# Weight loads cut into quarters and two more adding scatters moved to the tail, in a fused graph layer with routed experts

**Profiler page.** One profiled execution on the slowest core, in us unless ns is written; L12 is line 12 of the kernel. 1 busy time (PEld: TensorE's weight loads), 2 busy tenths in 40 slices (PEclk: granted clock), 3 DMA queues, 4 the chain that ended last, 5 costly groups with the idle time before them and its releaser, 6 DMA issues. The chain is left out here.

```text
span 753.3 us, 15904 instructions
## 1 busy us (share of the span) xinstructions
PE 672.4 (89%) x4820; PEld 633.4 (84%) x4820; DVE 474.8 (63%) x2570; ACT 247.5 (33%) x750; POOL 518.6 (69%) x524
## 2 busy tenths in 40 slices
PE   0486999999998999998998999999999998999990
PEld 0376899999988999988998899989899998899990
DVE  7987867775685576557557656856655675776110
ACT  3842133333332242332324223323332332344340
POOL 7777777777777777777777777777777775422222
PEclk9999899999999999999999999999999999999995
DMA  9899875677667566756756766676676667576631
GB/s 293 291 349 335 295 244 172 197 232 218 190 182 247 166 200 229 234 175 184 245 169 193 237 219 191 181 252 209 209 248 197 210 186 211 159 215 213 181 87 24
DMA packets 59082, 159.49 MB, mean 212 GB/s; under 512 B 10928, under 2 KB 36784, under 8 KB 50928
## 3 DMA queue, kind: packets, MB, share of 16 engines
q1 hardware_dynamic: 29856, 93.17, 36.2%
q0 software_dynamic: 29136, 65.23, 31.6%
HBM read 136.80 MB, written 21.56 MB: 210 GB/s over the span
## 5 line engine op out<-in xcount | busy, mean ns | idle before, releaser
L348 POOL DMA_INDIRECT G<-tab,idx x368 | 353.4, 960 | 113.8 <-issue 111.2
L942 ACT ACTIVATE hid_t<-ps_h,wx 128x128 f32<-128x128 f32 x440 | 125.5, 368 | 335.9 <-PE ps_h L1166 335.9
L1091 PE MATMUL ps_agg<-S,G 128*128 128x128 f32 x1568 | 199.1, 285 | 20.5 <-DMA G<-tab,idx 17.0
L1091 PEld LDWEIGHTS ps_agg<-S,G 128*128 128x128 f32 x1568 | 190.2, 200 | 24.9 <-DMA G<-tab,idx 20.9
L1166 PE MATMUL ps_h<-xe_t,wx 128*128 128x128 f32 x1760 | 207.2, 276 | 0.1
L1166 PEld LDWEIGHTS ps_h<-xe_t,wx 128*128 128x128 f32 x1760 | 203.5, 192 | 2.8 <-issue 1.1
L1183 PE MATMUL ps_o<-w_sb,hid_t 128*128 x880 | 199.5, 380 | 0.2
L1183 PEld LDWEIGHTS ps_o<-w_sb,hid_t 128*128 128x128 f32 x880 | 163.2, 191 | 21.2 <-issue 1.3
L546 DVE TENSOR_SCALAR S<-iota_f,rel,wgt_sb 128x128 f32<-128x128 f32 x392 | 123.7, 362 | 0.0
L403 POOL DMA_INDIRECT out<-y,y_idx x50 | 80.6, 1613 | 61.4 <-DMA out<-xs,y_idx 19.2
L788 DVE TENSOR_TENSOR y<-ps_o,wx 128x256 f32<-128x256 f32 x50 | 21.2, 425 | 122.1 <-PE ps_o L1183 122.0
(11 more groups left out here) (130 smaller groups left out, 609.5 us busy)
## 6 DMA issues: line engine op xcount, KB each, us to landing
wx<-W1x SPq DMA_DIRECT2D x55, 1158.0 KB, 5.8
w_sb<-W SPq DMA_DIRECT2D x8, 1024.0 KB, 15.9
xe<-buckets SPq DMA_DIRECT2D x55, 129.0 KB
G<-tab,idx POOLq DMA_INDIRECT x368
xs<-x SPq DMA_DIRECT2D x5, 640.0 KB, 10.6
tab<-wx SPq DMA_DIRECT2D x5, 640.0 KB, 7.1
out<-xs SPq DMA_DIRECT2D x25, 128.0 KB
buckets<-pad SPq DMA_DIRECT2D x8, 129.0 KB, 16.9
```

The source lines that it names most:

```text
L348: pool.indirect_dma_start(out=to, out_offset=None, in_=rows, in_offset=bass.IndirectOffsetOnAxis(ap=at, axis=0)).then_inc(done, 16)
L942: act.activation(hid_t[:, (k * KH + j) * P:(k * KH + j + 1) * P], ps_h[:, j // 4, j % 4 * P:(j % 4 + 1) * P], ACT.Gelu, bias=wx[:, w * WX ...
L1091: last = pe.matmul(ps_agg[:, g % 2, d * P:(d + 1) * P], G[:, s * D + d * P:s * D + (d + 1) * P], S[:, s * P:(s + 1) * P], start=(k == 0 an ...
```

**Old kernel.**

- median of 3 runs: 757.8 us (755.85 to 758.63)
- profiled execution, its own time: 754.88 us
- its span in the trace: 753.3 us
- TensorE busy, granted clock: 672.4 us (89%), 0.976
- GpSimd busy: 518.6 us (69%)
- TensorE waiting for gathered rows: 17.0 us
- packets of all DMA queues: 59082, 159.49 MB
- one weight load: 1158 KB, 5.8 us from issue to landing

**Reference program.**

```python
def gnn(xn, src, dst, w, w_nbr, w_own, bias):     # xn is the layer norm of x, 3125 x 256
    agg = segment_sum(w[:, None] * (xn @ w_nbr)[src], dst, 3125)
    return agg + xn @ w_own + bias
x = x + gnn(...)
xn = layernorm(x)
top_p, top_idx = top_k(softmax(xt @ Wr + br), 2)  # xt is layernorm(x): the routing sees the normed rows
xe = xn * ln_g[e] + ln_b[e]
y  = gelu(xe @ W1[e] + b1[e]) @ W2[e] + b2[e]
x  = x + sum over the two chosen experts of weight * y
```

**Modification.** Every load of `wx`, and every load of one expert's part of `w2_sb`, is made as four DMAs of a quarter of the columns each, and the waits count four times as many increments. Tiles 13 and 17 join `LATE`: their rows are kept in `xs` and their adding scatters issued after those of 21 and 25.

```diff
+    PIECES = 4
-    LATE = [FIRST - 7, FIRST - 5, 21, 25, 29]
+    LATE = [FIRST - 7, FIRST - 5, 21, 25, 29, 13, 17]
     ADDS = ([a for a in range(FIRST - 3) if a not in LATE] + TAIL + list(range(FIRST, FIRST + 4))
-            + [LATE[2], FIRST + 4, LATE[3], FIRST + 5, LATE[4]] + list(range(FIRST + 6, MT)))
+            + [LATE[2], LATE[5], FIRST + 4, LATE[3], LATE[6], FIRST + 5, LATE[4]] + list(range(FIRST + 6, MT)))
...
-                sp.dma_start(wx[:, a % NW * WX:(a % NW + 1) * WX], W1x[ds(e * P, P), :]).then_inc(w_in[a % NW], 16)
+                for k in range(PIECES):
+                    lo, hi = k * WX // PIECES, (k + 1) * WX // PIECES
+                    sp.dma_start(wx[:, a % NW * WX + lo:a % NW * WX + hi], W1x[ds(e * P, P), lo:hi]
+                                 ).then_inc(w_in[a % NW], 16)
...
             def out_weights(e):
-                sp.dma_start(w2_sb[:, e * KH * D:(e + 1) * KH * D], W2[:, e * KH * D:(e + 1) * KH * D]
-                             ).then_inc(w2_in, 16)
+                for k in range(PIECES):
+                    lo, hi = e * KH * D + k * KH * D // PIECES, e * KH * D + (k + 1) * KH * D // PIECES
+                    sp.dma_start(w2_sb[:, lo:hi], W2[:, lo:hi]).then_inc(w2_in, 16)
...
-                act.wait_ge(w_in[w], 16 * (a // NW + 1))
+                act.wait_ge(w_in[w], 16 * PIECES * (a // NW + 1))
...
-                pe.wait_ge(w_in[w], 16 * (a // NW + 1))
+                pe.wait_ge(w_in[w], 16 * PIECES * (a // NW + 1))
...
-                    pe.wait_ge(w2_in, 16 * E)
+                    pe.wait_ge(w2_in, 16 * PIECES * E)
```

**Effect.** Run time went up by 1.3%.

The changed kernel takes 768.3 us (median of 4 runs, 766.4 to 769.4) against 757.8 us in the same session: the ratio is 1.0132, with a 95% interval of 1.0109 to 1.0155. It is slower. The profiled execution has a span of 767.8 us against 753.3 us, 14.5 us more; the profiled execution before (754.88 us) was faster than its other runs and that of the changed kernel (769.43 us) the slowest of its four, so this is more than the 10.5 us of the medians.

What follows compares the result with a forecast made beforehand. GpSimd was taken to pace the body and the serial chain of adding scatters the end: chain ending at 742 against 744.16, 2 us saved, perhaps a microsecond or two more from gather latency; forecast 754.5 us, 748 to 761.

Steps and rivals of the forecast that it cites:

- the chain of adding scatters sets the end, with 13 steps instead of 11: Kernel's end: serial adding scatters, each waiting for the one before; starting at 674.6, ending at 742 against 744.16 us.
- quarter-size rows shorten a step beside the loads from 7.0 to 5.5 us: Chain under weight loads: scatters' small packets get through sooner, 5.5 us a step; 7.5 such steps up to about 716 us.
- The premise, that a load sharing the DMA engines stretches the step: Chain in the tail: steps take 7.0 us while weights load, 4.7 after the last load; both seem to share DMA engines.
- two instructions that start together: Chain in the tail: a weight load issued almost together with a scatter, both seeming to share the DMA engines in large packets.
- GpSimd paces the body, so that 3.9 us come back and everything later moves with it: Body until about 640 us: taking out two adding scatters of 1.63 + 0.30 us gives about 3.9 us; TensorE's later work follows.
- the predicted 674.6: Start of the end chain after the change, in us; before, the scatter at 678.52 started when its data were there.
- the quarters cost nothing in the slack of a tile: Weight loads: extra issues on SyncE (4 x 0.33 us) and thinner packets lie in the load's slack of a tile.
- The rival that the prediction named: End chain: step stays 7.0 us under load, chain ends some 5 us later, about 763 us; chance of slower 0.20.
- Its second reason: Tail, within the rival of about 763 us: the y buffers would hold back VectorE and TensorE too.

**Why the prediction was wrong.**

The main cause is the two steps added to the serial chain that ends the kernel. With the two scatters moved to the tail and whole loads, the kernel took 763.1 us; with the same two scatters issued nowhere it took 754.4 us. The 8.7 us between them are the price of two more steps in a chain in which each adding scatter waits for the landing of the one before. In the profile of the changed kernel 11.8 of its 14.5 us more lie in that chain. With the quarter loads alone the kernel took 758.8 us against 755.7, a ratio of 1.0014 (0.9981 to 1.0048).

**That the chain of adding scatters sets the end, with 13 steps instead of 11**, was right. In the changed kernel the rows of the last tile were written at 744.7 us, and their scatter started at 758.64 us.

**That quarter-size rows shorten a step beside the loads from 7.0 to 5.5 us** was wrong, and this step of the prediction was enough alone to turn the sign. The step stayed: 7.2 us in the changed kernel, 7.3 with the quarters alone, 7.0 before. The prediction let the chain run from 674.6 to 742 us, 67 us for 13 steps; the same sum with 7.2 us a step gives 75.5 us and an end near 750, later than the 744.16 us before. Measured were 77.4 us, from 681.20 to 758.64; one slow step of 6.3 us among the later ones is most of the rest, and the start was 6.6 us late as well. The premise, that a load sharing the DMA engines stretches the step, was right: with three quarters of the tail's weight bytes not loaded, the steps fell to 4.4 to 5.2 us and the changed kernel to 754.6 us. But it is the bytes in the way that count here: at the same bytes, four times as many packets of a quarter of the size left the step as it was (7.0 against 7.2 us), and at nearly the same number of packets (1560 against 1457 in 40 us) less than a third of the bytes made it 4.7 us. The prediction took the mechanism from two instructions that start together, which shows sharing and not its grain.

**That GpSimd paces the body, so that 3.9 us come back and everything later moves with it**, was half right. In the kernels without those two scatters in the body, the gather stream gains 1.94 us at each place. With whole loads the last gather came 2.6 to 3.0 us earlier, and with the two scatters moved to the tail the chain started 1.9 us earlier, not 3.9. In the changed kernel the gathers came 0.4 us later and the chain started 2.7 us later than before, 6.6 us behind the predicted 674.6. How much of a gain ahead of the chain reaches the end stays open: with the two scatters left out altogether the ratio is 0.9970 (0.9936 to 1.0004), which allows nothing and all of the 3.0 us. In the one profile of that kernel the chain took it back, with steps of about 7 us from 652 us on.

**That the quarters cost nothing in the slack of a tile** was probably wrong in the combination, by an amount that the runs hardly bound: the ratio is 1.0132 (1.0109 to 1.0155) for both parts and 1.0082 (1.0055 to 1.0109) for the scatters alone. The profiles show possible forms of the cost. Quarter rows take more time of the DMA engines for each byte. SyncE's queue in 680 to 720 us (packets, MB, share of 16 engines), before and then changed:

```profile
q1 hardware_dynamic: 1560, 7.55, 54.7%
```
```profile
q1 hardware_dynamic: 3928, 7.26, 59.1%
```

That is 7.2 and 8.1 points of share for each MB, 12% more; over the whole kernel it is 6% more time for the same 93.2 MB (37.8% of 767.8 us against 36.2% of 753.3). At the start the changed kernel's TensorE waits once 3.9 us for bucket rows, but only 0.9 us with the quarters alone; that the wait comes from the quarters is not shown. Which of the two kinds of load the cost comes from stayed open: with one of them whole again the kernel took 766.2 and 764.6 us, and the intervals overlap.

**The rival that the prediction named**, about 763 us if the step stays at 7.0 us, gave the right cause; that the two scatters alone with whole loads measured 763.1 us is in part luck. It was an end of the chain 5 us later than before, on a kernel of 757.8 us; measured were 8.4 us (752.58 against 744.16), on one of 755.7 us, and the changed kernel itself took 768.3. Its second reason was true and harmless: the `y` buffers did hold VectorE and TensorE back, TensorE by 3.7 us, but both were well ahead of the chain.

**What to carry to other kernels.**

A piece of work moved from a busy stretch to the tail is paid there at the price of the chain it joins: twice 1.93 us of issue time became two full round trips of 4.4 us or more, since each scatter waits for the landing of the last. Before moving more of it, look at how far the last result lies ahead of its own store (here its scatter started 8.2 us after its rows were written, even before the change): where that is above zero, the chain is already behind its data, and a step put into it lengthens the kernel: here two cost 8.7 us. And to relieve a latency-bound chain from a bulk transfer, take away bytes or move them in time; cutting them into smaller rows left the step as it was here.

**What the runs showed of the hardware that was not expected.**

An adding scatter of 128 rows of 1 KB takes mostly 4.4 to 5.2 us from start to the next start with the DMA engines otherwise nearly idle, and 7.0 to 7.3 us on the mean of six beside one load of 1158 KB for every tile, whether its rows are 9264 or 2316 bytes. Single steps vary, from 6.0 to 8.5 us in the profile with the quarter loads alone; and between 655 and 678 us, where weight loads are issued too but farther from the scatters, they took 4.5 to 7.0 us in the kernel before. The steps of about 7 us went with a load issued within about 1 us of the scatter (at 655.74 us beside the scatter of 655.78, 7.0 us), the short ones did not (664.43 beside 662.76, 4.8 us).

The granted clock of TensorE fell for a moment in a stretch of small work near the end of the body. The windows of the changed kernel, and of the kernel before (engine columns in the page's order, then granted clock, DMA share, GB/s):

```profile
648.00:652.00 4.00, 2.71 (x24) 2.35 (x22) 3.58 (x19) 2.56 (x9) 1.58 (x1) 1.00 0.52 155
652.00:654.00 2.00, 1.79 (x6) 1.39 (x5) 1.41 (x10) 1.88 (x5) 0.00 (x0) 0.57 0.79 194
654.00:656.00 2.00, 2.00 (x6) 1.59 (x6) 0.00 (x0) 0.00 (x0) 0.00 (x0) 0.58 0.99 269
```
```profile
648.00:652.00 4.00, 2.61 (x19) 2.09 (x19) 3.51 (x20) 2.62 (x9) 1.58 (x1) 1.00 0.73 232
652.00:654.00 2.00, 2.00 (x11) 1.77 (x10) 0.66 (x4) 1.01 (x4) 0.00 (x0) 1.00 0.96 297
```

Near 1.2 GHz instead of 2.4, the 16 second-layer matmuls at 652 us took 5.36 us instead of 3.71. TensorE had been busy for 2.71 of the four microseconds ahead of it, and 2.61 in the kernel before, where the clock stayed. The fall is in all three profiles with both loads in quarters and in the one with only `w2_sb` in quarters: in all four with `w2_sb` in quarters, and in none of the four with it whole. With one profile of each kernel this may be chance, and what tips it was not settled; the 1.65 us are part of the 2.7 us by which the changed chain starts late (the rows of tile 42 were written 0.9 us later than before, those of tile 43 2.6 us).

In every profile but those of the kernel before, of the kernel with the two scatters left out and of the one with three quarters of the tail's weight bytes not loaded, one scatter after the last load needed 6.0 to 6.5 us instead of 4.6. In the changed kernel it is the one that starts at 738.20 us; its own landing took 5.56 us, where the others after the loads took 3.7 to 4.0. Why stays open.
